# W1 tile copies in rows of 1 KB, hi and lo alternating in the buffer, in a gated attention and mixture-of-experts kernel

### Which function is being tuned?

```python
x = x + tanh(g_xattn) * xattn(layernorm(x), ctx, ctx, Wq, bq, Wk, bk, Wv, bv)
r = layernorm(x)
xn = layernorm(r) * gamma + beta
probs = softmax(xn @ router_w.T / 1.5)
w, idx = top_k(probs, 2)
y = silu(xn @ W1[e]) @ W2[e]            # for the two experts e of each token
x = x + tanh(g_ffn) * (sum_e w[e] * y + r)
```

### What was edited?

The copy of a tile's W1 is written to the buffer in four blocks of 512 fp16 (1 KB) per partition for each half, and in the buffer the blocks stand as hi, lo, hi, lo and so on; before, each half was one row of 2,048 fp16 (4 KB) per partition. The sources, the bytes, the number of copies and their waits are as they were. `hidden` reads each 128-column block of weights from its new place; the first tile still reads w_hi and w_lo directly.

```diff
--- before.py
+++ after.py
@@ -57,6 +57,7 @@
 
 SURE = 37
 BODY = 6
+QUARTERS = 4
 
 
 def gated_attention_moe(nc, x, ctx, g_x, g_f, wq, bq, wk, bk, wv, bv, gamma, beta, router, w1, w2, out):
@@ -127,7 +128,7 @@
         hl = view(3328, 3 * H // 2, F16).rearrange("p (s h) -> p s h", s=3)
         ys = view(4864, 3 * D).rearrange("p (s d) -> p s d", s=3)
 
-        w1_here = xs[:].rearrange("p t d -> p (t d)").bitcast(F16).rearrange("p (b c n) -> p b c n", b=2, c=2)
+        w1_here = xs[:].rearrange("p t d -> p (t d)").bitcast(F16).rearrange("p (b q c n) -> p b c q n", b=2, q=QUARTERS, c=2)
 
         ident = sb("ident", [P, P])
         before = sb("before", [P, P], BF16)
@@ -298,8 +299,8 @@
                 at, b = place(j), phase % 2
                 if not isinstance(j, int) or j > 2:
                     sp.wait_ge(h_ready, j * 2 - 2)
-                sp.dma_start(w1_here[:, b, 0], w_hi[:, bass.ds(at, CHUNK)]).then_inc(w1_in[b], 16)
-                sp.dma_start(w1_here[:, b, 1], w_lo[:, bass.ds(at, CHUNK)]).then_inc(w1_in[b], 16)
+                sp.dma_start(w1_here[:, b, 0], w_hi[:, bass.ds(at, CHUNK)].rearrange("p (q n) -> p q n", q=QUARTERS)).then_inc(w1_in[b], 16)
+                sp.dma_start(w1_here[:, b, 1], w_lo[:, bass.ds(at, CHUNK)].rearrange("p (q n) -> p q n", q=QUARTERS)).then_inc(w1_in[b], 16)
                 if isinstance(j, int) and STAGED + j < NW:
                     load_weights(STAGED + j)
 
@@ -995,10 +996,12 @@
                         pe.wait_ge(silu_done, j * 2 + (c // 4 - 1))
                     o = ps[:, c // 4, (c % 4) * P:(c % 4 + 1) * P]
                     for k in range(KD):
-                        part = slice(k * H + c * P, k * H + (c + 1) * P)
-                        pe.matmul(o, hi[:, part], xh[:, s, k], start=(k == 0), stop=False)
-                        pe.matmul(o, hi[:, part], xl[:, s, k], start=False, stop=False)
-                        ins = pe.matmul(o, lo[:, part], xh[:, s, k], start=False, stop=(k == KD - 1))
+                        at = k * H + c * P
+                        q, part = at // (CHUNK // QUARTERS), slice(at % (CHUNK // QUARTERS), at % (CHUNK // QUARTERS) + P)
+                        block_hi, block_lo = (w[:, at:at + P] if first else w[:, q, part] for w in (hi, lo))
+                        pe.matmul(o, block_hi, xh[:, s, k], start=(k == 0), stop=False)
+                        pe.matmul(o, block_hi, xl[:, s, k], start=False, stop=False)
+                        ins = pe.matmul(o, block_lo, xh[:, s, k], start=False, stop=(k == KD - 1))
                     if c % 4 == 3:
                         ins.then_inc(h_ready, 1)
 
```

### What did one profiled run look like?

One profiled execution on the slowest core, in us unless ns is written; L12 is line 12 of the kernel. 1 busy time (PEld: TensorE's weight loads), 2 busy tenths in 40 slices (PEclk: granted clock), 3 DMA queues, 4 the chain that ended last, 5 costly groups with the idle time before them and its releaser, 6 DMA issues.

```text
span 344.4 us, 8894 instructions
## 1 busy us (share of the span) xinstructions
PE 285.0 (83%) x3152; PEld 250.5 (73%) x3153; DVE 209.9 (61%) x547; ACT 147.3 (43%) x246; POOL 170.8 (50%) x158
## 2 busy tenths in 40 slices
PE   7788998912865786969998999899989998999640
PEld 2666787611364686959998999899989998999530
DVE  2878999989658197664645465546555555555300
ACT  1356978771464174614342534243434343434200
POOL 4323506203326345585666566666666666666520
PEclk9899988965788699989999999999999999999965
DMA  7963554684418989657877687777777777776226
GB/s 231 385 228 123 181 187 145 221 307 198 143 28 274 371 284 367 190 170 193 268 204 256 186 271 221 236 201 256 228 229 212 245 226 232 209 247 173 32 29 244
DMA packets 32579, 74.30 MB, mean 216 GB/s; under 512 B 4647, under 2 KB 18637, under 8 KB 32173
## 3 DMA queue, kind: packets, MB, share of 16 engines
q1 hardware_dynamic: 22544, 59.51, 46.7%
q0 software_dynamic: 8544, 9.99, 17.0%
q10 hardware_dynamic: 1469, 4.51, 3.3%
HBM read 27.06 MB, written 11.29 MB: 111 GB/s over the span
## 4 chain that ended last, share of the span: by engine, by line
PE 58%; DMA 14%; DVE 12%; issue 5%; POOL 4%; ACT 2%; SPq 1%; POOLq 0%; DVEq 0%; ACTq 0%
PE ps L999 9%; PE ps L1001 8%; PE ps L1000 8%; PE ps L1016 7%; PE ps L1017 7%; PE ps L1018 7%; DMA z_rows<-arena,dst 7%; DMA arena<-u_rows,src 6%; PE ps L981 2%; DVE arena L747 2%; POOL slot_w L392 2%; PE ps L894 2%; DMA xs<-in_x 2%; DVE w_lo L597 2%; DVE stats L604 2%
## 5 line engine op out<-in xcount | busy, mean ns | idle before, releaser
L999 PE MATMUL ps<-arena,xs 128*128 128x128 f16 x576 | 103.0, 224 | 6.4 <-issue 6.2
L1000 PE MATMUL ps<-arena,xs 128*128 128x128 f16 x576 | 103.0, 224 | 0.0
L1001 PE MATMUL ps<-arena,xs 128*128 128x128 f16 x576 | 103.0, 224 | 0.0
L558 ACT ACTIVATE ps<-ps 128x512 f32<-128x512 f32 x74 | 43.0, 581 | 132.6 <-PE ps L1001 132.6
L808 DVE SCALAR_TENSOR_TENSOR arena<-ps,arena 128x512 f16<-128x512 f32 x74 | 47.7, 686 | 80.6 <-ACT arena L564 78.2
L407 POOL DMA_INDIRECT z_rows<-arena,dst x37 | 59.9, 1618 | 71.0 <-DVE arena L801 62.4
L1016 PE MATMUL ps<-w_hi,arena 128*128 x296 | 81.7, 276 | 3.1 <-issue 3.1
L1017 PE MATMUL ps<-w_lo,arena 128*128 x296 | 81.5, 275 | 0.0
L1018 PE MATMUL ps<-w_hi,arena 128*128 x296 | 81.4, 275 | 0.0
L999 PEld LDWEIGHTS ps<-arena,xs 128*128 128x128 f16 x576 | 57.9, 101 | 9.3 <-issue 9.0
L1000 PEld LDWEIGHTS ps<-arena,xs 128*128 128x128 f16 x576 | 58.0, 101 | 0.2
(11 more groups left out here) (172 smaller groups left out, 327.9 us busy)
## 6 DMA issues: line engine op xcount, KB each, us to landing
xs<-w_hi SPq DMA_DIRECT2D x36, 512.0 KB, 3.3
xs<-w_lo SPq DMA_DIRECT2D x36, 512.0 KB, 4.4
stage<-in_L_ffn_W SPq DMA_DIRECT2D x16, 1024.0 KB, 6.5
xs<-in_x SPq DMA_DIRECT2D x4, 512.0 KB, 7.1
u_rows<-arena ACTq DMA_DIRECT2D x4, 512.0 KB, 5.4
z_rows<-xs ACTq DMA_DIRECT2D x1, 2048.0 KB, 6.3
out<-z_rows SPq DMA_DIRECT2D x2, 1024.0 KB, 6.5
arena<-u_rows,src POOLq DMA_INDIRECT x39, 4.0
```

Source lines behind the costliest of these rows:

```text
L558: act.activation(ps[:, 2 + half], ps[:, half], ACT.Silu, scale=1.0 / (W_SCALE * X_SCALE)).then_inc(silu_done, 1)
L999: pe.matmul(o, hi[:, part], xh[:, s, k], start=(k == 0), stop=False)
L1000: pe.matmul(o, hi[:, part], xl[:, s, k], start=False, stop=False)
L1001: ins = pe.matmul(o, lo[:, part], xh[:, s, k], start=False, stop=(k == KD - 1))
```

### What were the times without the change?

| what | value |
|---|---|
| time, median of 3 runs | 345.81 us (345.22 to 347.02) |
| the profiled execution: its own time, its span | 346.19 us, 344.4 us |
| TensorE busy (matmul), share of the span | 285.0 us, 83% |
| VectorE, ScalarE, GpSimd busy | 209.9, 147.3, 170.8 us |
| DMA moved in all | 74.30 MB, 216 GB/s on average |
| copies xs<-w_hi, xs<-w_lo: count, size, median issue to landing | 36 and 36, 512 KB, 3.3 and 4.4 us |
| gathers arena<-u_rows, scatters z_rows<-arena: median to landing | 4.0 us, 3.8 us |
| landing of the copies xs<-w_lo, 100 to 130 us, then 200 to 250 us: median | 8.3 us, 3.9 us |

### Faster or slower?

Slower: a run takes 0.95% more time than it did.

| | median | lowest to highest | runs |
|---|---|---|---|
| kernel before, same session | 347.13 us | 345.22 to 357.81 | 14 |
| changed kernel | 351.16 us | 347.66 to 355.55 | 14 |

The ratio is 1.0095, with a 95% interval of 1.0055 to 1.0136: the changed kernel is slower by about 3.3 us (0.0095 x 347.1), between 1.9 and 4.7.

What follows compares the result with a forecast made beforehand. TensorE was taken to set the pace from about 150 us, the chain through gathers and scatters before it. A gain of 4 to 5 us less 2 to 3 was put at 2 to 3 net: 345.8 - 2.5 = 343.3 us, range 338 to 352.

Steps and rivals of the forecast that it cites:

- 4 to 5 of 11 us of queueing would go: From 107 to 150 us, gathers and scatters wait behind 57 ns packets, not 166; a third to a half of 11 us excess goes.
- A 1 KB packet takes 57 ns and the copies 16 engine-us more per tile: In the steady loop, a tile's copies would take 58 us instead of 42, and the DMA share rise from 0.75 to about 0.93.
- The added packet time costs 2 to 3 us in the crowded stretch: From 107 to 150 us, the added 16 engine-us per tile cost 1 us for each of two or three tiles on the chain.
- The prediction's own way to end slower: In the crowded stretch, full engines hold up copies, loads and scatters for some seven tiles, 1 us each: 353 us; slower: chance 0.27.
- The steady loop keeps its time: From about 150 us on, copies land some 3 us before needed and the engines' work fits the 5.64 us period: no change.

### Why was the prediction wrong?

The main cause of the measured loss of 3.3 us (ratio 1.0095, interval 1.0055 to 1.0136) is that rows of 1 KB instead of 4 KB cost time at two places, and that the gathers and scatters gave nothing back for it.

The first place is the loop. Three traces with 4 KB rows there took 148.36 to 148.84 us from the copy for the tenth tile to that for the 36th, and three with 1 KB rows 149.92 to 150.82: on average 1.7 us more. All of this lies in the tiles in which TensorE loads entries of the expert table into its registers; the tiles without such a load took 5.52 us in every trace. Of the 1.7 us, 1.25 lie in four stops at the loop's turns (every six tiles), where TensorE stands until two such loads are done: 0.97 us a stop on average with 4 KB rows, 1.28 with 1 KB.

The second place is the stretch ahead of the loop, where the last weights are staged and the DMA engines are full: they moved 385 to 387 GB/s there with 4 KB rows and 355 to 359 with 1 KB. That such a loss of rate costs time was shown by enlarging it: rows of 256 bytes in the first seven tiles alone moved 264 GB/s, put the tenth tile back by 9.14 us and made the kernel 2.97% slower (1.75 to 4.18). Scaled by the rate, (385/357 - 1)/(385/264 - 1), or by the added engine time, 8.9 against 44 us per tile, this comes to 1.6 to 1.9 us for 1 KB. That share is an estimate and was not measured by itself: with 256 bytes TensorE also waited for a copy itself, which it did not with 1 KB.

Point by point:

- *Gathers and scatters would wait behind smaller packets, and 4 to 5 of 11 us of queueing would go.* This step failed, and it turned the sign. The gathers and scatters issued from 105 to 150 us took 69.4 us together with 4 KB rows, and 70.0 and 70.3 us in two profiles with 1 KB. The gather that the chain of waits runs through took 7.03 us before, then 7.10 and 6.73; a later one 8.45, then 9.08 and 9.11. The kernel got none of the 4 to 5 us. The Trainium skill, on its page "DMA: Bandwidth & Descriptors", section "Queues, rings and completion order", says that an engine turns from one queue to the next only after a packet, and that a packet is typically a group of some 9 to 17 descriptors. No run here shows how the rows were grouped, so it stays open whether that rule explains the unchanged gathers.
- *A 1 KB packet takes 57 ns and the copies 16 engine-us more per tile.* Right in kind, too high in size: 50 ns and 8.9 engine-us. The DMA share in the loop rose from 0.75 to 0.82, not to 0.93.
- *The added packet time costs 2 to 3 us in the crowded stretch.* Right in direction; the estimate above is 1.6 to 1.9 us. With 1 KB rows in the first seven tiles alone the kernel's ratio was 0.9952 to 1.0052, which allows this and doesn't show it. The prediction's own way to end slower, 353 us from full engines, named this place and made it too large.
- *The steady loop keeps its time, since the copies land early and the engines have room.* Between the table loads this held: 5.52 us a tile with rows of 4 KB, 1 KB and 512 bytes, at DMA shares up to 0.92. The prediction left out the loads, a term that it put at nothing. TensorE stood for 0.9 us at each turn already before the change, and the stops grew to 1.1 to 1.4 us. With one of the two loads moved behind the W1 matmuls the stops went, and the 4 KB kernel took 0.9818 of its time (0.9743 to 0.9894).

The sum was also taken too far: 4 to 5 us less 2 to 3 leaves 1 to 3 us, not 2 to 3. Without the gain that did not come, the prediction's own terms would have given 345.8 + 2.5 = 348.3 us, and with the loop's 1.7 us about 350.

What stays open: why the table loads take longer with small rows. It is not the engines' time alone, since rows of 512 bytes took 9.4 engine-us per tile more than rows of 1 KB and the loop was no longer (149.75 us); and no run kept the size of the rows and changed the alternating places or the longer issue of the copies. Moving one load did not close the distance either: the 1 KB kernel stayed 1.4% above the 4 KB one (about 0.9% uncertain), 2.1 us of it in its loop, where one load still stands ahead of the W1 matmuls. And ahead of the loop kernels differed by more than the estimated loss with the same rows: the copy for the seventh tile started at 140.3, 140.8 and 143.8 us in three traces with 4 KB rows up to there.

### What carries over to other kernels?

Cutting rows into smaller ones to help another queue's transfers is worth a test only if a trace shows that those transfers got shorter in such a mix; here the added time per row came and the better turn in the queue did not. Look for what stands on the path besides transfers that the kernel waits for by name: register loads at a loop's turn took longer with the smaller rows though no buffer came late, and moving one of them was worth more (1.8% with 4 KB rows) than the change cost. Where a stretch differs by several microseconds between executions, one pair of profiles doesn't place a loss. An experiment that enlarges the suspected part five times shows that it can lose time there; how much of the original loss it makes stays an estimate.

### What did the runs show of the hardware?

- The engine time of a row in a copy within SBUF, from the queue's time in four kernels: 166 ns for 4 KB, 50 for 1 KB, 30 for 512 bytes and 21 for 256 bytes. That is close to 12 ns for each row and 38 ns for each KB at all four sizes.
- The loop's tiles without a table load kept their 5.52 us with the DMA engines 0.92 busy. Where the engines were full (1.04 to 1.11 in the rows at 108 us), smaller rows lowered the rate from 385 to 355 and 264 GB/s.
- A load of one table entry from SBUF into a register of TensorE took 296 to 1,167 ns from 158 us on in these traces, 0.9 us and more at the turns of the loop with 1 KB rows, and up to 1,718 ns in the crowded stretch of the kernel before.
- SyncE was held up when it issued: the load of staged weights at 110 us took it 0.38 us before, and 2.00 us behind two copies with 1 KB rows. These are the lines of SyncE's timeline, of the kernel before and of the second profile of the changed kernel:

```profile
110.53 0.38 SPq L284 DMA_DIRECT2D stage<-in_L_ffn_W  x1
```

```profile
110.27 2.00 SPq L285 DMA_DIRECT2D stage<-in_L_ffn_W  x1
```
